# A perceiver layer on one core: probabilities transposed by DMA in cross-attention, context and weight loads on GpSimd's queue

## The chip, the cores and the metric

One Trainium2 chip, one of its cores. The metric is the device time of one execution in microseconds (us). Engines in the profile: PE (TensorE), DVE (VectorE), ACT (ScalarE), POOL (GpSimd), SP (SyncE, which here only issues DMAs); "SPq" and "POOLq" are the instruction queues from which DMAs are issued.

## The reference, cut to what matters

```
def _L0_xattn_ref(ix, iother, W, b):            # ix: layernorm(x), (2, 512, 512); iother: ctx_1024, (2, 8192, 512)
    ex = jnp.einsum('bld,ed->ble', ix, W) + b
    eother = jnp.einsum('bld,ed->ble', iother, W) + b
    scores = jnp.einsum('bld,bmd->blm', ex, eother)
    attn = jax.nn.softmax(scores, axis=-1)
    return jnp.einsum('blm,bmd->bld', attn, iother)
...
x = x + _L0_xattn_ref(_layernorm(x), ctx_1024, W, b)     # cross-attention: the stage that changes
x = x + _L0_attn_ref(_layernorm(x), ...)                 # retention with 16 heads
x = x + _L0_ffn_ref(_layernorm(x), ...)                  # eight experts, two for each token
```

Two batches of 512 queries attend to 8192 context rows of 512 numbers each. All numbers are float32.

## The kernel before, in words

`perceiver_layer` runs three stages one after the other, with a barrier of all engines between them: `cross_attention` (L197), `retention`, `experts`. Only the first changes. Matmuls need more precision than one fp16 number has, so each operand is split in two fp16 halves, hi and lo, and `three` (L70) multiplies hi by hi, hi by lo and lo by hi into one PSUM bank (L72 to L74).

Cross-attention folds W into the queries first (a preamble of some 54 us in the profile). Then it runs over **units**. A unit is one tile of 128 queries against one chunk of 512 context rows. There are 4 query tiles a batch and 16 chunks a batch, so 128 units; the four units of a chunk follow each other. A unit is

- PE, score: 12 matmuls (four pieces of the contraction, three products each) into bank 0 or 1;
- DVE: row maximum (L616), new running maximum (L618), the bias of the exponential (L621) and the drop of the maximum (L624);
- ACT: alpha = exp(drop) (L441), then exp(score + bias) from the bank to `prob` in SBUF, fp32, with the row sums (L444);
- PE: four fp32 transposes of `prob` (128x128 each) into bank 2 or 3 (L716);
- ACT: the hi half of the transposed probabilities, from PSUM to SBUF (L433); DVE: the lo half (L630);
- PE, context: 12 matmuls of the transposed halves with the chunk's rows (bank 4 or 5);
- DVE: the accumulator in SBUF is scaled by alpha and the bank added (L596), likewise the total (L601).

Each chunk arrives twice, as `ctx_t` (columns of the context, for the score) and `ctx_n` (rows, for the context product), 1 MB each, into two buffers that take turns. ACT splits off the hi half (L359, L367), DVE the lo half (L465, L471), one 128x512 piece of each a slot.

Order is written out by hand. `steps` (L268) calls `slot(i, j)` on every engine for the same sequence of slots: j from -2, then eight slots a pair of chunks. In slot j PE does the score of unit j+2, the transposes of unit j+1 and the context of unit j. ACT in slot j: in the first ten slots two pieces of the five 512x512 weight matrices of the next stage (`w_high`), a piece of `ctx_t` (`t_high`), a piece of `ctx_n` (`n_high`), the hi half of unit j+1, alpha and the exponential of unit j+2. DVE in slot j: accumulator and total of unit j-1, weight pieces (`w_low`, L458), `t_low`, `n_low`, the maximum steps of unit j+2, the lo half of unit j+1. The engines run their lists in order and wait for each other by semaphores: a score waits until the exponential two units back has freed its bank, and at a chunk's first unit until all four pieces of `ctx_t` are split; a context waits for the lo half and, at a chunk's first unit, for `n_low`.

SP issues all DMAs of this stage: the folded weight's pieces, x, both chunk loads (`chunk`, L310; a later chunk, `next_chunk`, L313, waits until the chunk two before is wholly split), the five weight matrices (`weight`, L318) between them, and after the last chunk sixteen 256 KB writes of zeros to `disp` in HBM (L341), whose end it awaits (L342) before the barrier. GpSimd only clears `all_ones`, `zeros` and, once the last tile of x is transposed, the accumulator (L349).

In the last pair, `finish` on DVE closes batch 0 (scale, residual, layer norm) between the units of batch 1, and PE adds norm transposes (L160) after the contexts of slots 5 and 7.

Of the kernel before, what the change touches and what calls it, by code (L numbers as in the profile page):

```python
# [15 lines left out]
F16 = mybir.dt.float16  # L16
# [6 lines left out]
P = 128  # L23
# [53 lines left out]
def perceiver_layer(nc, t):  # L77
    ARENA = 29 * 1024
# [118 lines left out]
def cross_attention(nc, t, s, arena):  # L197
# [3 lines left out]
    LT = SEQ_TILES  # L201

# [8 lines left out]
    pt_hi = arena.take([2 * 4, P], F16)  # L211
    pt_lo = arena.take([2 * 4, P], F16)
# [70 lines left out]
    with ExitStack() as ctx:  # L283
# [7 lines left out]
            "score", "cmax", "mnew", "nbias", "drop", "alpha", "prob", "pt_psum", "pt_hi", "pt_lo",  # L291
# [5 lines left out]
        def _(sp):  # L297
# [7 lines left out]
            def rows(name, i):  # L305
                if isinstance(i, int):
                    return t[name][i]
                return t[name][bass.ds(i, 1), :, :, :].rearrange("a p k m -> (a p) k m")

            def chunk(i, parity):  # L310
                sp.dma_start(ctx_t[:, parity, :, :], rows("ctx_t", i)).then_inc(sem[f"ct_in{parity}"], 16)
                sp.dma_start(ctx_n[:, parity, :, :], rows("ctx_n", i)).then_inc(sem[f"cn_in{parity}"], 16)
            def next_chunk(i, parity):  # L313
                for part in ("ct_hi", "ct_lo", "cn_hi", "cn_lo"):
                    sp.wait_ge(sem[part], (2 * i + parity - 1) * KD)
                chunk(2 * i + parity, parity)

            def weight(n):  # L318
                if n == 1:
                    sp.wait_ge(sem["wx_lo"], KD)  # L320
                elif n:
                    sp.wait_ge(sem["w_hi"], KD * (n - 1))
                    sp.wait_ge(sem["w_lo"], KD * (n - 1))
                sp.dma_start(raw_w[:, 1 - n % 2, :, :], t["w5"][n]).then_inc(sem[f"raw_in{n % 2}"], 16)
            chunk(0, 0)
            sp.dma_start(X[:, LT:TILES, :], t["x"][:, LT:TILES, :]).then_inc(sem[f"x_in{LT}"], 16)
            chunk(1, 1)
            weight(0)
            weight(1)
            next_chunk(1, 0)  # L330
            weight(2)
            weight(3)
            next_chunk(1, 1)
            weight(4)
            with sp.Fori(2, PAIRS) as i:
                for parity in range(2):
                    next_chunk(i, parity)
# [6 lines left out]
        @block.gpsimd  # L344
        def _(pool):
            pool.memset(all_ones, 1.0).then_inc(sem["ones"], 1)
            pool.memset(zeros, 0.0).then_inc(sem["zero"], 1)
            pool.wait_ge(sem["xt_psum"], TILES)
            pool.memset(acc[:, :, :], 0.0).then_inc(sem["acc_init"], 1)  # L349

        @block.scalar
        def _(act):
# [67 lines left out]
            def slot(i, j):  # L420
                if isinstance(i, int) and i == 0:
# [13 lines left out]
                v = PAIR * i + j + 2  # L435
                if within(i, j + 2):
                    m, q, new = (j + 2) % 2, (j + 2) % 4, (j + 2) // LT % 2
# [5 lines left out]
                    wait(act, sem["pt_psum"], v - 1)  # L443
# [10 lines left out]
        def _(dve):  # L454
# [131 lines left out]
            def slot(i, j):  # L586
# [17 lines left out]
                if isinstance(i, int) and i == 0:  # L604
                    w_low((j + 2) // 2, j % 2 * 2)
                    w_low((j + 2) // 2, j % 2 * 2 + 1)
                if within(i, j + 2 + LT):
                    t_low(*split_piece(i, j + 2))
                if within(i, j) and within(i, j + LT):
                    n_low(*split_piece(i, j))  # L610
                v = PAIR * i + j + 2
                if within(i, j + 2):
                    m, q, new = (j + 2) % 2, (j + 2) % 4, (j + 2) // LT % 2
                    c = cell(i, j + 2)
# [11 lines left out]
                v = PAIR * i + j + 1  # L626
                if within(i, j + 1):
                    m = (j + 1) % 2
                    dve.wait_ge(sem["pt_hi"], v + 1)
                    dve.scalar_tensor_tensor(out=pt_lo[:, 4 * m:4 * m + 4, :], in0=tp[2 + m][:, :, :],  # L630
                                             scalar=P_SCALE, in1=pt_hi[:, 4 * m:4 * m + 4, :],
                                             op0=ALU.mult, op1=ALU.subtract).then_inc(sem["pt_lo"], 1)
# [7 lines left out]
        def _(pe):  # L640
# [52 lines left out]
            def slot(i, j):  # L693
                v = PAIR * i + j + 2
                if within(i, j + 2):
# [1317 lines left out]
```

## Time and profile before

| | |
|---|---|
| median of three runs | 1366.25 us (1365.06 to 1368.2) |
| profiled execution, its own time | 1369.03 us |
| its span, first to last instruction | 1366.9 us |
| mean granted clock of PE | 0.974 |
| busy: PE, DVE, ACT, POOL | 95%, 71%, 49%, 10% of the span |
| DMA | 172.08 MB, 126 GB/s over the span |

A row of a timeline gives start, duration, engine, line of the kernel, operation, output <- input, count, and in brackets the idle time of the engine before it and what ended that. A row of stretches gives for each engine its busy time and instructions, then PE's granted clock (1.00 is full), the busy share of the 16 DMA engines and what they moved. A busy PE is not PE at its peak, since matmuls are pipelined. Cross-attention takes the time up to about 781 us.

### The profile page before, as it was taken

What the parts mean: (1) busy time and instruction counts of PE and PEld (TensorE: products, weight loads), DVE (VectorE), ACT (ScalarE), POOL (GpSimd) and SP (SyncE); (2) the same over time, 40 slices, a digit from 0 to 9 for tenths busy, and PEclk for the clock granted to TensorE, in tenths of its full rate; (3) what the DMA queues carried; (4) which work ended last, traced back from release to release, by engine and by line L of the source; (5) the groups of instructions that cost most, each with busy time, mean ns of one, the idle gap of its engine ahead of it and who ended that gap; (6) DMA issues with size and microseconds to landing.
All of it is one profiled execution on the core that took longest, in us unless ns stands there. A gap on an engine that the chain in (4) does not pass through costs nothing. (4 is left out here: it accounts for less than half of the span.)

```text
span 1366.9 us, 23772 instructions
## 1 busy us (share of the span) xinstructions
PE 1292.6 (95%) x8014; PEld 716.3 (52%) x8014; DVE 974.8 (71%) x1987; ACT 675.6 (49%) x1411; POOL 135.7 (10%) x112
## 2 busy tenths in 40 slices
PE   7999999999999999999999878877679999999998
PEld 3455555555555555555555434433356666666664
DVE  6597666766676666666667778877888666656667
ACT  4664444444444444444444333343456766676662
POOL 0100000000000000000000045532081000000022
PEclk9999999999999999999999999988789999999999
DMA  7233131212222221313133030000085756566563
GB/s 279 94 123 124 61 123 63 121 70 114 84 100 93 91 107 77 117 67 123 61 125 121 31 137 1 1 1 2 32 305 222 266 222 226 204 231 253 222 214 126
DMA packets 35791, 172.08 MB, mean 126 GB/s; under 512 B 6008, under 2 KB 6520, under 8 KB 18593
## 3 DMA queue, kind: packets, MB, share of 16 engines
q1 hardware_dynamic: 33184, 164.31, 32.1%
q0 software_dynamic: 2560, 7.15, 1.6%
q8 instruction: 29, 0.48, 0.1%
q14 instruction: 18, 0.14, 0.0%
HBM read 158.53 MB, written 14.16 MB: 126 GB/s over the span
## 5 line engine op out<-in xcount | busy, mean ns | idle before, releaser
L72 PE MATMUL bank<-arena_sb 128*128 128x512 f16 (+2 forms) x1840 | 634.6, 345 | 5.1 <-DVE arena_sb L1061 2.5
L74 PE MATMUL bank<-arena_sb 128*128 128x512 f16 (+2 forms) x1840 | 634.5, 345 | 0.0
L73 PE MATMUL bank<-arena_sb 128*128 128x512 f16 (+2 forms) x1840 | 634.5, 345 | 0.0
L74 PEld LDWEIGHTS bank<-arena_sb 128*128 128x128 f16 (+1 forms) x1840 | 180.2, 98 | 156.8
L72 PEld LDWEIGHTS bank<-arena_sb 128*128 128x128 f16 (+1 forms) x1840 | 180.0, 98 | 151.5 <-issue 8.4
L73 PEld LDWEIGHTS bank<-arena_sb 128*128 128x128 f16 (+1 forms) x1840 | 180.1, 98 | 142.8
L433 ACT ACTIVATE arena_sb<-bank 128x512 f16<-128x512 f32 x128 | 76.4, 597 | 310.3 <-PE bank L716 310.2
L596 DVE SCALAR_TENSOR_TENSOR XN_sb<-XN_sb,arena_sb,bank 128x512 f32 (+1 forms) x128 | 95.6, 747 | 123.2 <-PE bank L74 123.2
L1751 DVE SCALAR_TENSOR_TENSOR arena_sb<-arena_sb 128x512 f16<-128x512 f32 x256 | 157.9, 684 | 15.5 <-ACT arena_sb L1610 8.8
L616 DVE TENSOR_REDUCE arena_sb<-bank 128x1 f32<-128x512 f32 x128 | 88.5, 691 | 46.5 <-PE bank L74 46.3
L843 POOL TENSOR_TENSOR arena_sb<-arena_sb 128x256 f32<-128x256 f32 x32 | 35.1, 1126 | 760.5 <-DMA arena_sb<-q_sin 746.1
L630 DVE SCALAR_TENSOR_TENSOR arena_sb<-bank,arena_sb 128x512 f16<-128x512 f32 x128 | 87.5, 684 | 1.1 <-ACT arena_sb L433 1.1
L465 DVE TENSOR_TENSOR arena_sb<-arena_sb 128x512 f16<-128x512 f32 x128 | 87.5, 685 | 0.0
L471 DVE TENSOR_TENSOR arena_sb<-arena_sb 128x512 f16<-128x512 f32 x128 | 87.4, 685 | 0.0
L444 ACT ACTIVATE arena_sb<-bank,arena_sb 128x512 f32<-128x512 f32 x128 | 86.0, 672 | 0.0
L1788 DVE TENSOR_TENSOR arena_sb<-arena_sb 128x1024 f16<-128x1024 f32 x32 | 39.2, 1226 | 62.4 <-ACT arena_sb L1645 61.6
L1618 ACT ACTIVATE arena_sb<-arena_sb 128x512 f16<-128x512 f32 x128 | 70.0, 618 | 25.8 <-PE bank L74 25.8
L1635 ACT ACTIVATE arena_sb<-bank,arena_sb 128x256 f32<-128x256 f32 x128 | 53.2, 471 | 57.0 <-PE bank L74 56.8
L367 ACT ACTIVATE arena_sb<-arena_sb 128x512 f16<-128x512 f32 x128 | 79.0, 620 | 3.3 <-PE bank L74 0.9
L359 ACT ACTIVATE arena_sb<-arena_sb 128x512 f16<-128x512 f32 x128 | 78.7, 617 | 0.0
L716 PE MATMUL bank<-ident_sb,arena_sb 128*128 128x128 f32 x512 | 76.9, 273 | 1.4 <-ACT arena_sb L444 1.3
L716 PEld LDWEIGHTS bank<-ident_sb,arena_sb 128*128 128x128 f32 x512 | 63.9, 141 | 26.3 <-ACT arena_sb L444 2.4
(218 smaller groups left out, 1282.4 us busy)
## 6 DMA issues: line engine op xcount, KB each, us to landing
arena_sb<-fc SPq DMA_DIRECT2D x64, 1024.0 KB, 5.1
arena_sb<-ctx_t SPq DMA_DIRECT2D x32, 1024.0 KB, 4.8
arena_sb<-ctx_n SPq DMA_DIRECT2D x32, 1024.0 KB, 6.8
arena_sb<-w SPq DMA_DIRECT2D x5, 1024.0 KB, 8.8
disp<-arena_sb SPq DMA_DIRECT2D x16, 256.0 KB, 8.8
arena_sb<-disp SPq DMA_DIRECT2D x7, 512.0 KB, 5.7
expert_out<-arena_sb SPq DMA_DIRECT2D x7, 512.0 KB, 3.3
arena_sb<-fc_b SPq DMA_DIRECT2D x8, 256.0 KB, 3.3
```

The source lines that it names most:

```text
L72: pe.matmul(out, left_hi, right_hi, start=first, stop=False)
L73: pe.matmul(out, left_hi, right_lo, start=False, stop=False)
L74: return pe.matmul(out, left_lo, right_hi, start=False, stop=last)
L367: act.activation(n_hi[:, parity * KD + k, :], ctx_n[:, parity, k, :], ACT.Copy)\
L444: act.activation(prob[:, m, :], bank[m][:, :], ACT.Exp, bias=nbias[:, q:q + 1], accum_out=rows[:, q:q + 1]).then_inc(sem["prob"], 1)
L465: dve.tensor_tensor(t_lo[:, parity * KD + k, :], ctx_t[:, parity, k, :], t_hi[:, parity * KD + k, :], ALU.subtract).then_inc(sem["ct_lo"], 1)
L471: dve.tensor_tensor(n_lo[:, parity * KD + k, :], ctx_n[:, parity, k, :], n_hi[:, parity * KD + k, :], ALU.subtract).then_inc(sem["cn_lo"], 1)
L596: dve.scalar_tensor_tensor(out=sums, in0=sums, scalar=alpha[:, q:q + 1], in1=bank[4 + m][:, :], op0=ALU.mult, op1=ALU.add)\
L616: dve.reduce_max(cmax[:, q:q + 1], bank[m][:, :], AX).then_inc(sem["cmax"], 1)
L630: dve.scalar_tensor_tensor(out=pt_lo[:, 4 * m:4 * m + 4, :], in0=tp[2 + m][:, :, :], scalar=P_SCALE, in1=pt_hi[:, 4 * m:4 * m + 4, :], op0 ...
L716: last = pe.transpose(tp[2 + m][:, k, :], prob[:, m, k * P:(k + 1) * P], s["ident"][:, :])
L1751: dve.scalar_tensor_tensor(out=lo[:, par * KD + k, :], in0=raw[:, par, k, :], scalar=W_SCALE, in1=hi[:, par * KD + k, :], op0=ALU.mult, op ...
```

## The change: what it does

- The probabilities are no longer transposed on PE. ACT writes their hi half (scaled) and DVE their lo half side by side into `weighed` (128 x 1024 fp16), untransposed, from `prob` in SBUF; one `dma_start_transpose` a unit, issued by SP, turns the eight 128x128 blocks into one of four turns of `pt` (the count of two in `weighed`, `TURNS` = 4 in `pt`). PE waits for it before the context of the unit.
- Scores, maxima and exponentials run three units ahead of the contexts in place of two (`LEAD` = 3), and `ctx_t` is split one slot earlier.
- The loads of the chunks and of the five weights move from SP's queue to GpSimd's, each issue waiting there as before; chunk 0 waits for the third tile of x, chunk 1 for the second batch of x. SP issues the transposes in the order of the units, then the zero writes.
- The arena of SBUF grows from 29 x 1024 words to 30368.

The diff, cut to its core:

```diff
-    pt_hi = arena.take([2 * 4, P], F16)
-    pt_lo = arena.take([2 * 4, P], F16)
+    weighed = arena.take([2, 2 * CHUNK], F16)
+    pt = arena.take([TURNS * 8, P], F16)
...
-        for j in range(-2, PAIR):
+        for j in range(-LEAD, PAIR):
             slot(0, j)
...
+    def within_turns(i, place):
+        if not within(i, place):
+            return None
+        return 16 * (PAIR // TURNS * i + place // TURNS + 1)
...
         @block.sync
...
-            chunk(0, 0)
             sp.dma_start(X[:, LT:TILES, :], t["x"][:, LT:TILES, :]).then_inc(sem[f"x_in{LT}"], 16)
-            chunk(1, 1)
-            weight(0)
-            weight(1)
-            next_chunk(1, 0)
-            weight(2)
-            weight(3)
-            next_chunk(1, 1)
-            weight(4)
-            with sp.Fori(2, PAIRS) as i:
-                for parity in range(2):
-                    next_chunk(i, parity)
+            for v in range(UNITS):
+                m, turn = v % 2, v % TURNS
+                sp.wait_ge(sem["p_hi"], v + 1)
+                sp.wait_ge(sem["p_lo"], v + 1)
+                wait(sp, sem["av"], v - TURNS + 1)
+                sp.dma_start_transpose(pt[:, 8 * turn:8 * turn + 8, :], weighed[:, m, :])\
+                    .then_inc(sem[f"pt_in{turn}"], 16)
 
             sp.wait_ge(sem["zero"], 1)
             for n in range(EXPERTS * CAP // P):
...
         @block.gpsimd
...
+            def chunk(i):
+                if i >= 2:
+                    for part in ("ct_hi", "ct_lo", "cn_hi", "cn_lo"):
+                        pool.wait_ge(sem[part], (i - 1) * KD)
+                pool.dma_start(ctx_t[:, i % 2, :, :], t["ctx_t"][i]).then_inc(sem[f"ct_in{i % 2}"], 16)
+                pool.dma_start(ctx_n[:, i % 2, :, :], t["ctx_n"][i]).then_inc(sem[f"cn_in{i % 2}"], 16)
...
+            pool.wait_ge(sem["x_in2"], 16)
+            chunk(0)
+            pool.wait_ge(sem[f"x_in{LT}"], 16)
+            chunk(1)
+            weight(0)
+            weight(1)
             pool.wait_ge(sem["xt_psum"], TILES)
             pool.memset(acc[:, :, :], 0.0).then_inc(sem["acc_init"], 1)
+            chunk(2)
+            weight(2)
+            weight(3)
+            chunk(3)
+            weight(4)
+            for i in range(4, BATCH * CHUNKS):
+                chunk(i)
...
         @block.scalar
...
-                if within(i, j + 2 + LT):
-                    t_high(*split_piece(i, j + 2))
+                if within(i, j + LEAD + LT):
+                    t_high(*split_piece(i, j + LEAD))
                 if within(i, j) and within(i, j + LT):
                     n_high(*split_piece(i, j))
-                v = PAIR * i + j + 1
-                if within(i, j + 1):
-                    m = (j + 1) % 2
-                    act.wait_ge(sem["pt_psum"], v + 1)
-                    wait(act, sem["av"], v - 1)
-                    act.activation(pt_hi[:, 4 * m:4 * m + 4, :], tp[2 + m][:, :, :], ACT.Copy,
-                                   scale=P_SCALE).then_inc(sem["pt_hi"], 1)
...
                     act.activation(prob[:, m, :], bank[m][:, :], ACT.Exp, bias=nbias[:, q:q + 1],
                                    accum_out=rows[:, q:q + 1]).then_inc(sem["prob"], 1)
+                    act.wait_ge(sem["prob"], v + 1)
+                    turned = within_turns(i, j + LEAD - 2)
+                    if turned is not None:
+                        act.wait_ge(sem[f"pt_in{(j + LEAD - 2) % TURNS}"], turned)
+                    act.activation(weighed[:, m, 0:CHUNK], prob[:, m, :], ACT.Copy,
+                                   scale=P_SCALE).then_inc(sem["p_hi"], 1)
...
         @block.vector
...
+                v = PAIR * i + j + LEAD - 1
+                if within(i, j + LEAD - 1):
+                    m = (j + LEAD - 1) % 2
+                    dve.wait_ge(sem["p_hi"], v + 1)
+                    dve.scalar_tensor_tensor(out=weighed[:, m, CHUNK:2 * CHUNK], in0=prob[:, m, :],
+                                             scalar=P_SCALE, in1=weighed[:, m, 0:CHUNK],
+                                             op0=ALU.mult, op1=ALU.subtract).then_inc(sem["p_lo"], 1)
+                if isinstance(i, int) and i == 0 and j >= -2:
                     w_low((j + 2) // 2, j % 2 * 2)
...
-                v = PAIR * i + j + 1
-                if within(i, j + 1):
-                    m = (j + 1) % 2
-                    dve.wait_ge(sem["pt_hi"], v + 1)
-                    dve.scalar_tensor_tensor(out=pt_lo[:, 4 * m:4 * m + 4, :], in0=tp[2 + m][:, :, :],
...
         @block.tensor
...
-                    for k in range(CHUNK // P):
-                        last = pe.transpose(tp[2 + m][:, k, :], prob[:, m, k * P:(k + 1) * P],
-                                            s["ident"][:, :])
-                    last.then_inc(sem["pt_psum"], 1)
...
-                    pe.wait_ge(sem["pt_lo"], v + 1)
+                    pe.wait_ge(sem[f"pt_in{turn}"], within_turns(i, j))
                     wait(pe, sem["acc"], v - 1)
                     for k in range(CHUNK // P):
-                        last = three(pe, bank[4 + m][:, :], pt_hi[:, 4 * m + k, :], pt_lo[:, 4 * m + k, :],
+                        last = three(pe, bank[4 + m][:, :], pt[:, 8 * turn + k, :], pt[:, 8 * turn + 4 + k, :],
```

## Rows read from the trace of the kernel before

**Rows 1.** Busy time by stretches: the middle of cross-attention (columns as said above).

```profile
300.00:500.00 200.00, 200.00 (x999) 100.16 (x997) 138.18 (x322) 91.27 (x216) 0.00 (x0) 1.00 0.25 94
```

**Rows 2.** Timeline, PE: from one unit's transposes to the next unit's.

```profile
400.62 0.60 PE L716 MATMUL bank<-ident_sb,arena_sb 128*128 128x128 f32 x4
401.06 0.38 PE L72 MATMUL bank<-arena_sb 128*128 128x512 f16 x1
...
406.24 0.60 PE L716 MATMUL bank<-ident_sb,arena_sb 128*128 128x128 f32 x4
```

**Rows 3.** Who waited for whom, PE, 60 to 800 us (total, times, longest).

```profile
PE bank L716 <- ACT arena_sb L444: 1.3, 1, 1.3
```

**Rows 4.** Timeline, ACT, the same unit: alpha, end of the exponential, a split.

```profile
402.12 0.20 ACT L441 ACTIVATE arena_sb<-arena_sb 128x1 f32<-128x1 f32 x1 [0.27 <-DVE arena_sb L624]
...
402.80 0.19 ACT L444 ACTIVATION_READ_ACCUMULATOR arena_sb<-bank,arena_sb 128x1 f32 x1
402.89 0.62 ACT L359 ACTIVATE arena_sb<-arena_sb 128x512 f16<-128x512 f32 x1
```

**Rows 5.** Timeline, DVE, the same unit: a low half of a context piece.

```profile
405.24 0.69 DVE L471 TENSOR_TENSOR arena_sb<-arena_sb 128x512 f16<-128x512 f32 x1
```

**Rows 6.** Timeline, DVE: first maximum step's end, then one slot with weights.

```profile
57.93 0.15 DVE L624 TENSOR_TENSOR arena_sb<-arena_sb 128x1 f32<-128x1 f32 x1
...
81.84 0.69 DVE L616 TENSOR_REDUCE arena_sb<-bank 128x1 f32<-128x512 f32 x1
...
84.56 1.29 DVE L458 SCALAR_TENSOR_TENSOR w_lo_sb<-arena_sb,w_hi_sb 128x512 f16<-128x512 f32 x2
85.77 0.69 DVE L465 TENSOR_TENSOR arena_sb<-arena_sb 128x512 f16<-128x512 f32 x1
...
86.98 0.68 DVE L616 TENSOR_REDUCE arena_sb<-bank 128x1 f32<-128x512 f32 x1
...
88.08 0.15 DVE L624 TENSOR_TENSOR arena_sb<-arena_sb 128x1 f32<-128x1 f32 x1
```

**Rows 7.** Timeline, PE: transposes of unit 7.

```profile
97.32 0.60 PE L716 MATMUL bank<-ident_sb,arena_sb 128*128 128x128 f32 x4
```

**Rows 8.** Timeline, PE and DVE: end of the last context, DVE's last step.

```profile
775.22 1.04 PE L160 MATMUL bank<-ident_sb,XN_sb 128*128 128x128 f32 x8
...
779.11 0.75 DVE L555 SCALAR_TENSOR_TENSOR X_sb<-XN_sb,arena_sb,X_sb 128x512 f32<-128x512 f32 x1
```

**Rows 9.** Busy time by stretches: PE after the pause between the stages.

```profile
781.00:785.00 4.00, 3.89 (x11) 1.45 (x12) 3.10 (x10) 1.49 (x2) 0.00 (x0) 0.57 0.69 236
```

**Rows 10.** DMA: a queue (packets, MB, share); issues (KB each, median us to landing).

```profile
q0 software_dynamic: 2560, 7.15, 1.6%
...
arena_sb<-ctx_t SPq DMA_DIRECT2D x32, 1024.0 KB, 4.8
...
disp<-arena_sb SPq DMA_DIRECT2D x16, 256.0 KB, 8.8
...
out<-X_sb SPq DMA_DIRECT2D x8, 256.0 KB, 2.1
arena_sb<-wxn SPq DMA_DIRECT2D x4, 256.0 KB, 4.1
...
w_lo_sb<-expert_out,arena_sb POOLq DMA_INDIRECT x8, 3.5
```

**Rows 11.** Busy time by stretches: DMA during the zero writes.

```profile
720.00:722.00 2.00, 2.00 (x13) 1.15 (x12) 1.43 (x3) 0.59 (x1) 0.00 (x0) 1.00 1.06 407
```

**Rows 12.** Timeline, POOL: one indirect DMA issued.

```profile
1334.98 1.00 POOL L1593 DMA_INDIRECT w_lo_sb<-expert_out,arena_sb  x1 [0.30 <-issue]
```

**Rows 13.** Timeline, ACT: chunk 0 split at the start.

```profile
17.73 2.18 ACT L359 ACTIVATE arena_sb<-arena_sb 128x512 f16<-128x512 f32 x4
```

**Rows 14.** Timeline, SP's queue: the zero writes.

```profile
710.62 10.04 SPq L341 DMA_DIRECT2D disp<-arena_sb  x16
```

**Rows 15.** Who waited for whom, SP, 700 to 790 us.

```profile
SPq L283 <- DMA disp<-arena_sb: 8.0, 1, 8.0
```

More of the change, by code:

```diff
@@ L77, in perceiver_layer @@
 def perceiver_layer(nc, t):
-    ARENA = 29 * 1024
+    ARENA = 30368
     with ExitStack() as top:
@@ L201, in cross_attention @@
     LT = SEQ_TILES
+    LEAD = 3
+    TURNS = 4
     raw_w = arena.take([2, KD, D])
@@ L290, in cross_attention @@
             "ct_in0", "ct_in1", "cn_in0", "cn_in1", "ct_hi", "ct_lo", "cn_hi", "cn_lo",
-            "score", "cmax", "mnew", "nbias", "drop", "alpha", "prob", "pt_psum", "pt_hi", "pt_lo",
+            "score", "cmax", "mnew", "nbias", "drop", "alpha", "prob", "p_hi", "p_lo",
+            "pt_in0", "pt_in1", "pt_in2", "pt_in3",
             "av", "acc", "total", "recip", "recip_s", "x1", "zero", "zeroed"]
@@ L347, in _, with weight @@
             pool.memset(zeros, 0.0).then_inc(sem["zero"], 1)
+            def chunk(i):
[4 more added lines that the diff above has]
+                pool.dma_start(ctx_n[:, i % 2, :, :], t["ctx_n"][i]).then_inc(sem[f"cn_in{i % 2}"], 16)
+            def weight(n):
+                if n == 1:
+                    pool.wait_ge(sem["wx_lo"], KD)
+                elif n:
+                    pool.wait_ge(sem["w_hi"], KD * (n - 1))
+                    pool.wait_ge(sem["w_lo"], KD * (n - 1))
+                pool.dma_start(raw_w[:, 1 - n % 2, :, :], t["w5"][n]).then_inc(sem[f"raw_in{n % 2}"], 16)
+            pool.wait_ge(sem["x_in2"], 16)
[4 more added lines that the diff above has]
+            weight(1)
             pool.wait_ge(sem["xt_psum"], TILES)
             pool.memset(acc[:, :, :], 0.0).then_inc(sem["acc_init"], 1)
+            chunk(2)
[5 more added lines that the diff above has]
+                chunk(i)
         @block.scalar
@@ L603, in slot @@
                        .then_inc(sem["total"], 1)
-                if isinstance(i, int) and i == 0:
+                v = PAIR * i + j + LEAD - 1
[5 more added lines that the diff above has]
+                                             op0=ALU.mult, op1=ALU.subtract).then_inc(sem["p_lo"], 1)
+                if isinstance(i, int) and i == 0 and j >= -2:
                     w_low((j + 2) // 2, j % 2 * 2)
                     w_low((j + 2) // 2, j % 2 * 2 + 1)
-                if within(i, j + 2 + LT):
-                    t_low(*split_piece(i, j + 2))
+                if within(i, j + LEAD + LT):
+                    t_low(*split_piece(i, j + LEAD))
                 if within(i, j) and within(i, j + LT):
                     n_low(*split_piece(i, j))
[L611 to L614, printed above, removed]
+                v = PAIR * i + j + LEAD
+                if within(i, j + LEAD):
+                    m, q, new = (j + LEAD) % 2, (j + LEAD) % 4, (j + LEAD) // LT % 2
+                    c = cell(i, j + LEAD)
                     dve.wait_ge(sem["score"], v + 1)
@@ L707, in slot @@
                     last.then_inc(sem["score"], 1)
-                v = PAIR * i + j + 1
-                if within(i, j + 1):
-                    m = (j + 1) % 2
-                    pe.wait_ge(sem["prob"], v + 1)
-                    if isinstance(i, int) and i == 0 and j == -1:
-                        pe.wait_ge(sem["q"], BATCH * KD)
-                    wait(pe, sem["pt_lo"], v - 1)
-                    for k in range(CHUNK // P):
-                        last = pe.transpose(tp[2 + m][:, k, :], prob[:, m, k * P:(k + 1) * P],
-                                            s["ident"][:, :])
-                    last.then_inc(sem["pt_psum"], 1)
                 v = PAIR * i + j
                 if within(i, j):
-                    m, par = j % 2, j // LT % 2
+                    m, par, turn = j % 2, j // LT % 2, j % TURNS
                     if j % LT == 0:
                         pe.wait_ge(sem["cn_lo"], v + KD)
-                    pe.wait_ge(sem["pt_lo"], v + 1)
+                    pe.wait_ge(sem[f"pt_in{turn}"], within_turns(i, j))
                     wait(pe, sem["acc"], v - 1)
                     for k in range(CHUNK // P):
-                        last = three(pe, bank[4 + m][:, :], pt_hi[:, 4 * m + k, :], pt_lo[:, 4 * m + k, :],
+                        last = three(pe, bank[4 + m][:, :], pt[:, 8 * turn + k, :], pt[:, 8 * turn + 4 + k, :],
                                      n_hi[:, par * KD + k, :], n_lo[:, par * KD + k, :],
```

39 lines of the change are left out of this document (9 added, 30 removed).

## The prediction

> **What bounds the kernel now.** I read first the busy time by stretches of time, for the middle of cross-attention [rows 1]. The reader is to see that TensorE (PE) is busy for all 200 us of a 200 us stretch at a granted clock of 1.00, while VectorE (DVE) is busy 69%, ScalarE (ACT) 46% and the DMA engines a quarter. A busy PE need not be at its peak, so I read the order of PE's instructions next [rows 2]: 12 score matmuls, four fp32 transposes of the probabilities, 12 context matmuls, and the next four transposes 5.62 us later. The first context matmul starts 0.44 us after the transposes; the list shows no idle time before any instruction. Of PE's waits between 60 and 800 us one belongs to the units, 1.3 us in all [rows 3]. So the stage is PE's own work: 128 units of 5.617 us. What leaves PE's queue shortens it, until another chain takes over.
>
> **What leaves PE, and what it is worth.** Four transposes a unit, 0.432 us by the starts [rows 2], leave a unit of 5.185 us, that is 2.592 us for each half (score, context). Over 128 units that is 55.3 us, if PE stays the bound throughout. The other edits decide how much of it remains.
>
> **The two conversions.** The fp16 high part moves from PSUM to SBUF on ACT, the low part likewise on DVE. ACT's SBUF conversion has a row, 0.62 us, and so have DVE's two-input operations on SBUF, 0.69 us, one start every 0.60 [rows 4 to 6]. The old ones took 0.60 and 0.68, so the work is the same. The order is new: ACT converts right after the exponential, behind a wait for it, and DVE's low part waits for that, with the splits and the next row maximum queued behind. From the end of the running-maximum step to the high part this is 0.04 + 0.87 (alpha to the end of the accumulator read) + 0.05 + 0.62 + 0.05 = 1.63 us [rows 4]; the hand-overs of 0.05 are estimates. In steady state DVE's loop is then 1.63, low part 0.61, two splits 1.21, maximum and its three small steps 1.25 [rows 6]: 4.70 us, under 5.185. PE hides it.
>
> **The first eleven slots.** Here the cover is gone. In slots -2 to 7 DVE also splits two weight pieces a slot, 1.21 us [rows 6], so its loop is 4.70 + 1.21 = 5.91 us, above 5.185 (5.31 in slots -2 and -1, which have no context-row split). Before, DVE took 5.14 us a slot there (81.84 to 86.98 [rows 6]), under PE's 5.617, since sums, splits and maximum ran without that wait. The first maximum step ends at 58.08 [rows 6]. The tenth after it ends at 58.08 + 2 x 5.31 + 8 x 5.91 = 116.0; 1.63 + 0.61 + 0.69 later, at 118.9, chunk 3 is split and PE may start score 12. Before, score 12 started at 97.32 + 4 x 5.617 - 2.59 = 117.2 [rows 7]. From 118.9 PE has 116 scores and 119 contexts left, 235 x 2.592 = 609.1, and 0.86 (twice four transposes) for the norm transposes in between, so the last context ends at about 728.9; before, it ended at 775.2 [rows 8]. That is **-46.3 us**: 55.3 less 9 lost at the start. Were the start free of loss it would be -55; a pause that also halves the clock, as the wait between the stages does (0.57 for 4 us) [rows 9], would cost 1.5 to 2 us more. I take -46.3.
>
> **The DMA transpose.** 256 KB a unit, SBUF to SBUF, on SP's queue, which no longer carries loads. The trace of before has no DMA transpose. Its landing I bound by the kernel's 256 KB transfers: 2.1 us (output stores) to 8.8 (zero writes queued sixteen deep), and take 4, by the weight loads' 4.1 and the indirect gather's 3.5 [rows 10]. What it must keep: low part ready to context needed is about 11 us (two slots and the score half), and the high part two units later, which waits to overwrite its source, leaves about 8.5. So a landing up to 8.5 costs nothing in the middle; queued behind ACT's wait are the next slot's splits. The other limit is how long one occupies the DMA engines: below, 0.26 MB at the 407 GB/s of the zero writes [rows 11], 0.65 us; above, 1,024 packets of 256 bytes (the row length is my reading of the 128-column blocks), 64 to an engine, each as dear as the mean packet of the indirect queue, 1.6% of 16 x 1366.9 us over 2,560 packets = 0.137 us [rows 10], 8.8 us. Between ends so far apart I take the nearer row, a 256 KB transfer that lands in 4 us in all and so occupies less: under 5.185, hidden. The last unit's context waits for a landing of 4 where about 4.4 are free: 0.5 us at most.
>
> **Loads on GpSimd's queue.** Each chunk's reload is issued when chunk c is wholly split (slot 4c-1), and its first piece is wanted in slot 4c+1, one slot earlier than before. From landing to the next issue the loop is ACT 0.67, one DVE split pair and maximum 2.45, one steady slot 4.70, most of another 3.54: 11.4 us. Four slots are 20.7 us, so a load may take 9.3 us. The load lands in 4.8 from SP [rows 10]; GpSimd's queue adds 3.5 - 2.1 = 1.4 (256 KB indirect gather against the store), with 1.00 us of it spent on the instruction [rows 12], and one transpose ahead of it 0.7: 6.9, hidden with 2.4 to spare. Bounds: 4.8 to 11. At the start chunk 0 now waits for a tile of x and lies behind the other 1 MB of x; ACT took it at 17.73 without a wait [rows 13]. I count 0.5 us (0 to 2). The memset of the accumulator stays ahead of chunk 2 on GpSimd, whose first piece is wanted only in slot 1.
>
> **The zero writes, moved behind 128 transposes.** SP used to issue the 16 zero blocks from 710.62 and ended its wait for them at 720.66 + 8.0 = 728.7, under cover [rows 14, 15]. Now they follow the last transpose. From the start T of the last score: contexts 124 to 127 and a norm transpose end at T + 13.8, and DVE finishes 4.6 us later as before [rows 8], T + 18.4. The last low part is done at T + 6.9, SP's instruction takes perhaps 0.5, and 4.19 MB at 407 GB/s [rows 11] with 2 us to the first byte and the last landing take 12.4: T + 19.8; by the 18.1 us that the block took before, T + 25.5. So 1.4 to 7 us are exposed; I take 2.5, near the low end, since 2 MB of loads shared the 18.1.
>
> **Sum:** -46.3 + 0.5 + 0.5 + 2.5 = -42.8. The profiled execution took 1369.0 us around a span of 1366.9 and would take 1326; the median of the runs shown is 1366.25, 2.8 lower, so I predict 1323.5 us.
>
> **A rule against the change.** The row says four transposes cost PE 0.43 us a unit [rows 2]. The Trainium skill (VectorE: DVE Perf Modes, The three transpose paths) has a full 128x128 bf16 block at 390 ns on TensorE and 1309 ns on the DMA crossbar, and advises TensorE where PSUM will do. If its 1309 ns were the spacing of eight blocks in one transfer, a unit would take an estimated 10.5 us, and the sum would turn from -43 to about +630. No run here shows it.
>
> **Rivals.**
> - *The transpose stream becomes the bound (slower, 0.19).* Place: the DMA engines, once a unit. It decides from 5.185 us of occupation on, and at about 5.55 the gain is gone (60.5 + 128 x 5.55 + 2.6 = 773.5). At the upper bound of 8.8 the stage ends at 60.5 + 1126 + 2.6 = 1189, and the kernel takes about 1780 us. For it: 256-byte pieces, and loads that fill the engines for 5 us of every 20. Against it: the engines are three quarters idle [rows 1]. The rule above is this rival's.
> - *The chunk load becomes the bound (0.15).* From 9.3 us of landing on, each further microsecond lengthens some 30 chunk periods: at 10 us +21, so 1345; at 11 us +51, 1374. For it: a slower queue and transposes in its way. Against: 2.4 us of room. The Trainium skill (DMA: Bandwidth & Descriptors, Issuing engine by pattern) puts simple loads on SyncE's queue, calling that path generally faster; the rows agree in direction, 2.1 against 3.5 us.
> - *DVE and ACT stay the bound after the start (0.04):* if conversions and hand-overs add 0.5 us to the steady loop of 4.70, PE's unit stays near 5.3 and the time is about 1340. The start's 5.91 against 5.185 speaks for it, 69% busy against it.
>
> **How the numbers follow.** Forecast 0.62; the rivals 0.19, 0.15 and 0.04. The forecast's own range is 1314 (no loss at the start) to 1333 (all bounds at their dear end). To hold 8 in 10 the range takes in the load rival up to 11 us and some of the third: 1314 to 1375; most of the transpose rival stays outside. Within 0.2%, 2.7 us, a measurement of this kernel can't tell a change from none. Faster: 0.61 + 0.11 of the load rival + 0.03 of the third = 0.75; slower: 0.19 + 0.03 = 0.22; the rest 0.03.
>
> **What would show it.** Right: PE's units start 5.18 to 5.19 us apart from score 12 on, with no transposes on PE; its pauses before scores 3, 4, 8 and 12 sum to about 10 us and name a DVE split or ACT; transposes land in 3 to 6 us; loads on GpSimd's queue in 6 to 8; SP's zero writes end after DVE's last step. Wrong: PE waiting once a unit for the transposes (first rival), ACT waiting once a chunk for the load (second), or units of 5.3 us with DVE at 90% (third).

## The result, and the profile after

The changed kernel takes 1321.58 us (median of four runs, 1318.3 to 1326.53) against 1367.0 for the kernel before on the same chip, a ratio of 0.967 [0.964, 0.971]. The forecast was 1323.5. The profiled execution took 1318.3 us around a span of 1316.4.

The middle of the stage, in the view of busy time by stretches (busy time and instructions of PE, PEld, DVE, ACT and POOL, then granted clock, DMA share, GB/s) of the changed kernel:

```profile
300.00:500.00 200.00, 200.00 (x928) 90.69 (x927) 147.01 (x348) 97.07 (x231) 9.41 (x18) 1.00 0.56 153
```

PE is still the engine without a gap, as in [rows 1]; DVE is at 74%, and the DMA engines went from a quarter to 56%. A unit has 24 matmuls now: 928 / 24 = 38.7 units in 200 us. Two starts that lie 24 matmuls apart in PE's timeline show the length of a unit, to be held against [rows 2]:

```profile
398.65 0.38 PE L73 MATMUL bank<-arena_sb 128*128 128x512 f16 x1
...
403.83 0.38 PE L73 MATMUL bank<-arena_sb 128*128 128x512 f16 x1
```

They are 5.18 us apart. The next rows show what PE waits for from 50 to 760 us (total, times, longest), and the same pauses in its timeline:

```profile
PE bank L72 <- PEq L111: 7.4, 1, 7.4
PE bank L72 <- DVE arena_sb L476: 5.3, 3, 3.1
...
PE bank L72 <- ACT arena_sb L449: 2.3, 1, 2.3
```

```profile
62.34 0.39 PE L72 MATMUL bank<-arena_sb 128*128 128x512 f16 x1 [2.35 <-ACT arena_sb L449]
...
70.80 0.39 PE L72 MATMUL bank<-arena_sb 128*128 128x512 f16 x1 [3.11 <-DVE arena_sb L476]
...
94.29 0.39 PE L72 MATMUL bank<-arena_sb 128*128 128x512 f16 x1 [0.91 <-DVE arena_sb L476]
...
116.77 0.39 PE L72 MATMUL bank<-arena_sb 128*128 128x512 f16 x1 [1.33 <-DVE arena_sb L476]
```

These are scores 3, 4, 8 and 12, the four that the prediction named, 7.7 us together, and no unit waits after them. What paces them is DVE, seen in the drop, the last of its small steps behind each row maximum:

```profile
55.96 0.15 DVE L642 TENSOR_TENSOR arena_sb<-arena_sb 128x1 f32<-128x1 f32 x1
61.23 0.15 DVE L642 TENSOR_TENSOR arena_sb<-arena_sb 128x1 f32<-128x1 f32 x1
...
66.50 0.15 DVE L642 TENSOR_TENSOR arena_sb<-arena_sb 128x1 f32<-128x1 f32 x1
72.36 0.15 DVE L642 TENSOR_TENSOR arena_sb<-arena_sb 128x1 f32<-128x1 f32 x1
78.24 0.15 DVE L642 TENSOR_TENSOR arena_sb<-arena_sb 128x1 f32<-128x1 f32 x1
...
113.47 0.15 DVE L642 TENSOR_TENSOR arena_sb<-arena_sb 128x1 f32<-128x1 f32 x1
```

Its slots take 5.27 us in slots -2 and -1, then 5.87, against PE's 5.18. In this execution the granted clock falls behind the longest pause, from 1.00 (2.4 GHz) towards half (1.2 GHz), as the stretches show:

```profile
70.00:74.00 4.00, 3.20 (x11) 1.31 (x12) 3.23 (x9) 1.71 (x6) 0.00 (x0) 0.77 0.34 66
74.00:78.00 4.00, 4.00 (x16) 1.68 (x15) 3.85 (x7) 2.16 (x5) 0.53 (x1) 0.81 0.48 82
```

The DMA rows of the stage (issue to landing in the last column), to be read against [rows 10]:

```profile
arena_sb<-ctx_t POOLq DMA_DIRECT2D x32, 1024.0 KB, 5.4
arena_sb<-ctx_n POOLq DMA_DIRECT2D x32, 1024.0 KB, 7.8
...
disp<-arena_sb SPq DMA_DIRECT2D x16, 256.0 KB, 3.1
...
arena_sb<-arena_sb SPq DMA_TRANSPOSE x128, 3.1
```

And between 300 and 700 us, the queue that carries the transposes and nothing else there:

```profile
q1 hardware_dynamic: 81312, 20.19, 27.4%
```

Its 20.19 MB are the data of 77 transposes. That makes 1,056 packets of about 250 bytes a transpose, and 0.274 x 400 / 77 = 1.42 us of all sixteen engines for each. Last comes the end of the stage, on three engines' timelines, with SP's wait for the zero writes (total, times, longest):

```profile
721.21 9.33 SPq L325 DMA_DIRECT2D disp<-arena_sb  x16
726.30 1.04 PE L160 MATMUL bank<-ident_sb,XN_sb 128*128 128x128 f32 x8
730.20 0.75 DVE L566 SCALAR_TENSOR_TENSOR X_sb<-XN_sb,arena_sb,X_sb 128x512 f32<-128x512 f32 x1
734.69 0.58 PE L72 MATMUL bank<-w_hi_sb,xt_hi_sb 128*128 128x512 f16 x1 [7.36 <-PEq L111]
```

```profile
SPq L291 <- DMA disp<-arena_sb: 2.7, 1, 2.7
```

SP's wait for the zero writes behind its 9.33 us of issuing is 2.7 us, so they end at 733.2, 2.3 us after DVE (730.95), and the next stage starts behind them.

**Where the time went.** Score 0 started at 53.61 before and at 52.06 now (the granted clock was 0.57 from 40 to 44 us in the one execution and 1.00 in the other; the changed kernel profiled again gave 54.41). From score 0 to the last context: 721.61 us before, 674.24 now, -47.4. The pause behind it, from the start of the last norm transposes to the next stage's first matmul, was 5.89 and is 8.39, +2.5. Both together are -44.9; with the 1.55 us of score 0 the next stage starts 46.4 us earlier, against 45.4 between the medians. The span differs by 50.5: the stages after this one, which the change doesn't touch, took 585.8 us in that execution of the kernel before and 581.7 in this one, and between 580.3 and 587.1 in the other profiled runs that follow. The granted clock differs with them: 0.95 over these stages where they took up to 584.0 us, 0.94 where they took 585.2 or more. A difference of 2 or 3 us in a whole time can be that, and I read small effects at the place where they arise.

### The profile page after: what moved, and what is told of

Its sections match the earlier page's. It is cut to its first block and busy times, and to the rows that moved or that the text cites. A ratio compares the mean times of both kernels' runs of the same rounds, so it can differ in the third digit from the quotient of the medians.

```text
span 1316.4 us, 22848 instructions
## 1 busy us (share of the span) xinstructions
PE 1235.0 (94%) x7502; PEld 655.4 (50%) x7502; DVE 964.3 (73%) x1987; ACT 677.1 (51%) x1411; POOL 170.8 (13%) x181
## 5 line engine op out<-in xcount | busy, mean ns | idle before, releaser
L446 ACT ACTIVATE arena_sb<-arena_sb 128x1 f32<-128x1 f32 x128 | 26.0, 203 | 322.6 <-DVE arena_sb L642 322.6
L1751 DVE SCALAR_TENSOR_TENSOR arena_sb<-arena_sb 128x512 f16<-128x512 f32 x256 | 158.0, 686 | 17.8 <-ACT arena_sb L1610 11.0
L619 DVE SCALAR_TENSOR_TENSOR arena_sb<-arena_sb 128x512 f16<-128x512 f32 x128 | 88.1, 688 | 19.1 <-ACT arena_sb L455 18.1
L337 POOL DMA_DIRECT2D arena_sb<-ctx_t x32 | 17.1, 534 | 575.5 <-DVE arena_sb L482 563.4
L455 ACT ACTIVATE arena_sb<-arena_sb 128x512 f16<-128x512 f32 x128 | 80.6, 630 | 7.5
L1618 ACT ACTIVATE arena_sb<-arena_sb 128x512 f16<-128x512 f32 x128 | 70.0, 618 | 26.3 <-PE bank L74 26.1
L379 ACT ACTIVATE arena_sb<-arena_sb 128x512 f16<-128x512 f32 x128 | 78.2, 613 | 0.0
L371 ACT ACTIVATE arena_sb<-arena_sb 128x512 f16<-128x512 f32 x128 | 78.2, 613 | 0.0
L1610 ACT ACTIVATE arena_sb<-arena_sb 128x512 f16<-128x512 f32 x128 | 69.9, 622 | 13.4 <-DMA arena_sb<-fc 13.4
```

Of the source, the lines that this page charges most:

```text
L371: act.activation(t_hi[:, parity * KD + k, :], ctx_t[:, parity, k, :], ACT.Copy)\
L455: act.activation(weighed[:, m, 0:CHUNK], prob[:, m, :], ACT.Copy, scale=P_SCALE).then_inc(sem["p_hi"], 1)
L619: dve.scalar_tensor_tensor(out=weighed[:, m, CHUNK:2 * CHUNK], in0=prob[:, m, :], scalar=P_SCALE, in1=weighed[:, m, 0:CHUNK], op0=ALU.mult ...
L1751: dve.scalar_tensor_tensor(out=lo[:, par * KD + k, :], in0=raw[:, par, k, :], scalar=W_SCALE, in1=hi[:, par * KD + k, :], op0=ALU.mult, op ...
```

## The experiments

Twelve kernels ran, four on each of three chips and the kernel before beside them; the changed kernel itself was among the second four. Kernels from different chips are compared by their ratios to the kernel before, and a difference in us between them is rough. Line numbers move by a few lines between kernels. The changed kernel's own:

> The changed kernel itself, as the measure for the runs beside it. Every theory expects its time again, 1318 to 1327 us, a ratio of 0.965 to 0.970 to the kernel before. If it comes out at 1326 or more here, most of what the doubled transposes cost (1331.3 us) is the chip's and not the second transpose's.

It took 1320.88 us (1318.32 to 1324.87), a ratio of 0.967 [0.964, 0.970], the same as before.

**The loads on GpSimd's queue alone**, in the kernel before:

```diff
-                sp.dma_start(ctx_t[:, parity, :, :], rows("ctx_t", i))...
+                pool.dma_start(ctx_t[:, i % 2, :, :], t["ctx_t"][i])...
```

> The kernel before, with one part of the change alone: context and weight loads on GpSimd's queue, PE still transposing. My theory (the gain is PE's 0.43 us of transposes a unit): no change, within 3 us of 1367; PE's units stay 5.62 us apart, ctx_t lands in 5.4 to 6 us. Rival (a good part of the 45 us comes from the move of the loads): 1325 to 1350 us.

It took 1367.45 us against 1367.33, a ratio of 1.000 [0.999, 1.002]; `ctx_t` lands in 5.1 us, a little sooner than expected. The move alone is worth nothing.

**The same move undone in the changed kernel**: the loads written out among the transposes on SP, GpSimd's queue without loads.

```diff
+                if done % LT == LT - 1 and done > 0 and (done + 1) // LT + 2 < BATCH * CHUNKS:
+                    chunk((done + 1) // LT + 2)
```

> The changed kernel with the loads of the context and the weights back on SP's queue, written out among the transposes (a chunk's two loads after the transpose of every fourth unit), GpSimd's queue left empty. My theory: SP's instructions of a unit are one transpose of 1.2 us and at most two loads of 0.7 us in 5.2 us, so the queue they are issued on is worth nothing by itself: 1318 to 1325 us. The rival, that the move to GpSimd's queue is part of the gain, because a load's wait on a conversion would hold up the transposes behind it (or a transpose's wait the loads), expects a loss of 0.5 us or more in each of 32 chunks: 1337 us or more.

It took 1323.47 us, a ratio of 0.968 [0.966, 0.969], with three waits of 6.2 us together up to 130 us and landings of 5.2 and 7.6 us. The rival of a blocked queue is gone: which queue issues the loads doesn't matter here.

**Four fp32 transposes put back on PE**, of the identity tile, beside the DMA's:

```diff
                 if within(i, j):
+                    for k in range(CHUNK // P):
+                        pe.transpose(tp[2 + j % 2][:, k, :], s["ident"][:, :], s["ident"][:, :])
```

> The changed kernel with four fp32 transposes of the identity tile put back into TensorE's stream in every unit, read by nobody and waiting for nobody; the probabilities still go by DMA. My theory is that the gain is those four instructions and nothing else: a unit back at 5.6 us (5.185 + 4 x 0.108), 128 x 0.432 = +55 us less the part that lies in stalls of the start (some 5): 1367 to 1378 us, so no faster than the kernel before and up to 0.8% slower for what the change loses at the stage's end. The rival, that the waits on the probabilities and their halves held TensorE up before and their going made the gain, expects well under half of that: 1322 to 1345 us.

It took 1373.28 us, a ratio of 1.005 [1.004, 1.007] to the kernel before, and 52.4 us more than the changed kernel beside it (1320.88). The stretch of the middle:

```profile
300.00:500.00 200.00, 200.00 (x1000) 100.41 (x998) 134.82 (x322) 90.04 (x215) 9.42 (x18) 1.00 0.49 140
```

A unit has 28 instructions: 1000 / 28 = 35.7 units, 5.60 us each. The gain is those four instructions, and without it the change costs 7 us by the medians. In the profiled runs 5.3 of them lie between score 0 and the next stage's start: the waits of the start that remain (4.1 us), a pause 0.8 longer at the end of the stage, and half a microsecond that I can't place. The rest is no more than the later stages differ between runs.

**The transposes doubled and trebled**, each extra one into a spare place read by nobody, ScalarE waiting for it as for the first:

```diff
+                    for d in range(2):
+                        sp.dma_start_transpose(spare[...], weighed[:, m, :])...
```

> The changed kernel, where from unit 8 on each transpose is issued a second time into space that nothing reads. One occupies the 16 DMA engines about 1.4 us, the loads 1.3 us a unit, so 4.1 of 5.18 us. My theory (transposes are hidden with room): within 3 us of 1321, PE's units 5.18 us apart. Rival (the transposes are close to binding, by landing time or by contention with the loads): units above 5.3 us, 1335 us or more.

> The same with two extra transposes a unit. By occupation three take 4.2 us and the loads 1.3, 5.5 of 5.18 us: my theory gives units of about 5.5 us, 1335 to 1370 us, PE or ACT waiting for transposes. Rival (occupation is not what adds up, since transfers overlap): units of 5.18 us, 1321. Other rival (SP's 1.23 us an instruction, 3.7 us a unit, is the limit): the same 1321.

They took 1331.34 us (0.973 [0.972, 0.975]) and 1433.81 us (1.048 [1.046, 1.049]). The next two rows are the middle with two a unit, then with three:

```profile
300.00:500.00 200.00, 196.42 (x907) 88.10 (x906) 144.95 (x341) 95.02 (x226) 10.47 (x20) 1.00 0.87 200
```

```profile
300.00:500.00 200.00, 169.99 (x773) 73.59 (x771) 123.45 (x290) 81.29 (x192) 8.37 (x16) 1.00 0.97 210
```

Two a unit miss the expectation of no change: the time lies 7 us above its upper end. From score 0 to the last context 681.0 us pass, 6.7 more than in the changed kernel, and the pause behind it is 1.9 longer. In the stretch shown, 907 / 24 gives units of 5.29 us, and in the stage ScalarE waited 29 times for a transpose, up to 3.3 us, while the DMA engines were at 87%. Three a unit stop at 97%, 773 / 24 gives 6.21 us. So the transpose stream becomes the bound where the engines are full, first in single waits, and the one transpose of the change is far from it. The step from two to three was mis-sized because I had added three transposes to the loads' time when alone, 1.3 us a unit; at 97% the loads took about 1.7.

**Two dummy loads of 1 MB ahead of each chunk's**, then one, from chunk 6 on:

```diff
+                if i >= 6:
...
+                    for half in range(2):
+                        pool.dma_start(raw_w[:, half, :, :], t["w5"][half]).then_inc(sem["late"], 16)
```

> The changed kernel with two loads of 1 MB, read by nobody, ahead of each chunk's two on GpSimd's queue from chunk 6 on. My theory has a chunk of the context paced by 11.4 us plus the landing of its first load, against 20.7 us of TensorE, so a threshold at 9.3 us. A second load lands 2.4 us behind the first now (5.4 and 7.8 us), so the chunk's first would land at 10.2 to 11.5 us: 0.9 to 2.2 us a chunk over 26 chunks, +23 to +57 us, 1344 to 1380 us. The rival (the transfers have far more room than that, and only a full set of DMA engines would show) expects within 4 us of the changed kernel.

It took 1384.6 us, a ratio of 1.012 [1.009, 1.015]. The theory holds, but the size is above the range. The rows show one chunk in the run with two: GpSimd's queue, then ScalarE, whose wait is the load's, then GpSimd again:

```profile
410.56 1.05 POOL L341 DMA_DIRECT2D arena_sb<-w  x2 [21.01 <-DVE arena_sb L487]
...
420.90 0.63 ACT L376 ACTIVATE arena_sb<-arena_sb 128x512 f16<-128x512 f32 x1 [3.34 <-DMA arena_sb<-ctx_t]
...
433.49 1.05 POOL L341 DMA_DIRECT2D arena_sb<-w  x2 [20.85 <-DVE arena_sb L487]
```

The load is used 10.34 us after the first issue, as expected, and 12.59 us pass from there to the next issue where the prediction had 11.4. That makes 22.9 us for this chunk, and 23.1 on average. TensorE itself waits in this run for a transpose, once a chunk (44.0 us in 25 waits; a transpose lands in 6.8 us here, in 3.1 in the changed kernel). That isn't what paces the run: from 130 to 700 us no step of the ring from load to splits to next issue waits for a transpose, and ScalarE waits 78.8 us for `ctx_t`. VectorE's timeline shows a part of the 12.59:

```profile
427.17 0.68 DVE L487 TENSOR_TENSOR arena_sb<-arena_sb 128x512 f16<-128x512 f32 x1
427.77 0.68 DVE L639 TENSOR_REDUCE arena_sb<-bank 128x1 f32<-128x512 f32 x1
428.73 0.27 DVE L641 TENSOR_SCALAR arena_sb<-arena_sb 128x1 f32 x1 [0.28 <-DVE arena_sb L639]
...
432.07 0.68 DVE L487 TENSOR_TENSOR arena_sb<-arena_sb 128x512 f16<-128x512 f32 x1
```

The step after the maximum starts 0.96 us behind it, where the prediction's rows have 0.72 (rows 6, from the first pair), and the loop (427.17 to 432.07) is 4.90 us, not 4.70. The 0.72 belongs to the slots that are written out: the changed kernel shows 0.72 in the first pair and in the last, and 0.96 to 1.06 in seven of eight slots of the loop over the pairs between. A later run (the weight splits below) writes two more pairs out, and there the same step follows in 0.72 us and the loop takes 4.67:

```profile
165.50 0.68 DVE L636 TENSOR_REDUCE arena_sb<-bank 128x1 f32<-128x512 f32 x1
166.22 0.27 DVE L638 TENSOR_SCALAR arena_sb<-arena_sb 128x1 f32<-128x1 f32 x1
...
170.17 0.69 DVE L636 TENSOR_REDUCE arena_sb<-bank 128x1 f32<-128x512 f32 x1
```

What in the loop takes the quarter of a microsecond is not shown. And GpSimd's instruction starts 0.74 us after the last split ends (432.75 to 433.49), which I had not counted. So 8.1 us were free for a load, not 9.3. One dummy load tests that number:

> The changed kernel with one load of 1 MB, read by nobody, ahead of each chunk's two from chunk 6 on (two before). My theory as the two loads left it: a chunk is paced by 12.6 us from the first split to the issue of the next loads, not 11.4, and by the landing of its first load, so the landing may take 8.1 us at 20.7 us of TensorE. With one load ahead it lands 7.6 to 8.4 us after the chunk's first issue: just inside or just outside, 0 to 0.3 us a chunk over 26 chunks, 1321 to 1329 us. A threshold at 9.3 us, as the prediction put it, expects 1321 us flat; the rival that the added traffic itself slows the transposes or the loads, in proportion to its bytes, expects half of the loss of two, 1350 to 1355 us.

It took 1323.92 us, a ratio of 0.968 [0.967, 0.970]. `ctx_t` lands 7.1 us after its own issue, 0.5 us behind the dummy's: 7.6 of 8.1, and PE's units show no wait. The loss starts with the second load, not in proportion to the bytes.

**The zero writes.** First all sixteen on GpSimd's queue behind the last chunk's loads:

```diff
-            for n in range(EXPERTS * CAP // P):
-                sp.dma_start(s["disp"][n * P:(n + 1) * P, :], zeros)...
...
+            for n in range(EXPERTS * CAP // P):
+                pool.dma_start(s["disp"][n * P:(n + 1) * P, :], zeros)...
```

> The changed kernel with the 16 zero writes issued by GpSimd after its last chunk load, as early as before the change. My theory (the zero writes behind the last transpose hold the barrier back): the pause between the last context on PE and the next stage's first matmul falls from 8.4 to about 5.9 us, the whole by 2 to 3 us. Rival (the pause is something else, or the writes now delay the last transposes or loads): pause above 7.5 us, or PE waits for transposes at the end, no gain.

It took 1329.2 us, a ratio of 0.971 [0.970, 0.973] against the 0.967 of the changed kernel: a loss where I expected a gain. The pause at the end fell from 8.40 to 5.82 us, as the mechanism said, but one transpose came too late. PE's timeline, and the least, median and greatest length (ns) of SP's transposing instruction:

```profile
689.67 0.60 PE L72 MATMUL bank<-arena_sb 128*128 128x512 f16 x1 [3.98 <-DMA arena_sb<-arena_sb]
```

```profile
L320 SPq DMA_TRANSPOSE arena_sb<-arena_sb x128: 1232/1232/7282, 60.1 to 727.3; - x128
```

The 4 MB burst held SP's transposing instruction for 7.3 us while the DMA engines were full (393 to 404 GB/s from 680 to 688 us), and TensorE waited 3.98 us; the 0.60 us of the matmul behind the wait goes with a granted clock of 0.72 from 688 to 692 us. From score 0 to the last context 680.2 us pass, 6.0 more than in the changed kernel; the other part of the loss lies in the later stages (586.6 us). Second, one write behind each of chunks 8 to 23:

> The changed kernel with the sixteen zero writes of the expert buffer taken off the tail of the transposes: GpSimd issues one behind the loads of each of chunks 8 to 23. My theory: they then lie beside TensorE's work with 0.6 us of the DMA engines each, no transpose waits behind a burst, and the pause at the stage's end falls from 8.4 us to the 4.9 us that it had with the burst on GpSimd's queue: 1316 to 1320 us where the changed kernel takes 1321, 3 to 4 us less. Rival: the pause is set by something else that comes last (the last normalisation, the launch of the next stage), nothing moves, within 1 us. Second rival: each write delays a transpose or a load beyond its room, slower by up to 16 us.

```profile
733.70 0.59 PE L72 MATMUL bank<-w_hi_sb,xt_hi_sb 128*128 128x512 f16 x1 [4.90 <-PEq L111]
```

PE's idle time is 4.9 us in place of 7.4 and no transpose is late (from the last norm transposes to this start 5.94 us, 8.40 in the changed kernel beside it). So 2.5 us are gained there; the 3 to 4 of the expectation held the 8.4 of the one measure against the 4.9 of the other. The whole time, 1320.81 us against 1320.88, doesn't show those 2.5 us: the stages behind took 585.8 us here and 580.3 in the other profiled run. So the gain is shown in the stage, and in the whole time it is not.

**The weight splits one a slot**, over twenty slots, in place of two a slot over ten, on ScalarE as on VectorE. For this the slots of the next two pairs are written out and leave the loop, and chunks 3 and 4 are issued ahead of weights 3 and 4:

```diff
-                if isinstance(i, int) and i == 0 and j >= -2:
-                    w_low((j + 2) // 2, j % 2 * 2)
-                    w_low((j + 2) // 2, j % 2 * 2 + 1)
+                if isinstance(i, int) and -2 <= PAIR * i + j < N_W * KD - 2:
+                    w_low((PAIR * i + j + 2) // KD, (j + 2) % KD)
```

> The changed kernel with the twenty splits of the weight tiles taken one a slot over slots -2 to 17 instead of two a slot over the first ten. My theory: the 6.4 us of waits of TensorE in the start, and the 1.5 us that its half clock costs behind the longest of them, come from a VectorE loop of 5.87 us against 5.185; with one split a slot the loop is 5.27 us, and what stays is the first wait or two: 3 to 6 us less than the changed kernel's 1321, 1315 to 1318 us. Rival: the loop in the start hangs on ScalarE's or the loads' timing, or the slots just move the waits to a later place: 1320 to 1323 us.

```profile
63.59 0.39 PE L72 MATMUL bank<-arena_sb 128*128 128x512 f16 x1 [1.75 <-ACT arena_sb L452]
...
70.84 0.39 PE L72 MATMUL bank<-arena_sb 128*128 128x512 f16 x1 [1.90 <-DVE arena_sb L479]
...
91.91 0.39 PE L72 MATMUL bank<-arena_sb 128*128 128x512 f16 x1 [0.17 <-DVE arena_sb L479]
```

Two long waits are left; four short ones make 0.7 us more. From score 0 (53.91) to the last context (723.20) 669.3 us pass, 5.0 less than in the changed kernel, as expected. A written-out slot with one split takes 5.27 us; in the loop it would take some 5.5 by an estimate from its 4.90 and 0.61 for the split, above PE's 5.18, and part of the loss would have stayed. The pause behind is 8.96 us, 0.6 longer. The median, 1321.16 (1316.5 to 1321.9), ratio 0.965 [0.963, 0.968], misses it: the later stages took 586.9 us in the profiled run, at the slow end of their spread.

**Both together**, the thin zero writes and the spread splits:

> Both at once: the weight splits one a slot, and the zero writes one behind the loads of each of chunks 8 to 23 on GpSimd's queue. My theory adds the two: 3 to 6 us off the start and 2.5 us off the stage's end, where the pause goes to 4.9 us: 1312 to 1317 us. The zero writes by themselves shortened the pause by 2.5 us and left the whole time where it was (1320.8 us); if that was the clock granted later and not chance, the whole gives only the start's part, 1315 to 1318 us.

It took 1315.53 us (1310.21 to 1319.77), a ratio of 0.962 [0.959, 0.966], the lowest median of all. Its interval still touches that of the changed kernel (0.967 [0.964, 0.970] when run again), so that it beats the changed kernel, by some 5 us, is likely and not settled. At its place the gain is plain:

```profile
728.95 0.38 PE L72 MATMUL bank<-w_hi_sb,xt_hi_sb 128*128 128x512 f16 x1 [4.90 <-PEq L111]
```

The next stage starts at 728.95 us, where the changed kernel had 734.69 and 737.02. Counted from score 0 these are 675.2 us against 682.6 in both profiles of the changed kernel: 7.4 less, which is the 5.0 and the 2.5 added.

## Why the prediction came out as it did

- *Four transposes leave PE: 0.432 us a unit.* This was right: a unit takes 5.18 us, and putting them back gives 5.60 and +52.4 us.
- *The conversions cost the same.* This was right: 0.63 and 0.69 us. That PE hides them holds. VectorE's steady loop was put 0.2 us too low, 4.70 for 4.90: the figure fits the slots that are written out (4.67), from which its rows came, and not the loop over the pairs.
- *The start.* The loop of 5.91 is 5.87, the 5.31 is 5.27, and the waits stand before the scores that were named, 7.7 us where about 10 were expected. The missing 2 us are the granted clock: from 70 to 78 us it was 0.77 and 0.81, which stretched PE's work by (0.23 + 0.19) x 4 = 1.7 us. The prediction put such a fall at 1.5 to 2 us on top of the sum. It cost nothing, because VectorE's loop set the start of score 12: in the run with thin zero writes the clock stayed at 1.00 from 60 to 84 us, the four pauses were 9.3 us, and score 12 started 64.68 us after score 0, here 64.71. The first drop ended at 56.1 in place of 58.08, and score 12 started at 116.77, not 118.9, for the same 2 us. -46.3 came out as -47.4. Spreading the splits removes 5.0 us of this loss.
- *The transpose.* It lands in 3.1 us (4 taken) and occupies 1.42 us, between the bounds of 0.65 and 8.8, near the end that was taken. That choice went by a row of another kind of transfer, so that it held was in part luck. The upper bound had nearly the right number of packets and a price six times too high: 1.42 x 16 / 1,056 = 0.022 us a packet, not 0.137. The price of an indirect queue's packet was no guide. The last unit's 0.5 us didn't appear.
- *The rule against the change.* The transposes here take 1.42 us for eight blocks, 0.18 us a block; a second one a unit made units of 5.29 us, and only the third passed TensorE clearly, at 6.21. The Trainium skill (VectorE: DVE Perf Modes, The three transpose paths) gives 1309 ns for a bf16 block on the DMA crossbar; read as a spacing, which would have made a unit 10.5 us by estimate, it doesn't hold for eight fp16 blocks in one transfer in this trace. The advice that the prediction quotes, TensorE where PSUM will do, stands in the section Rules for kernel authors of the same page of the Trainium skill; here, with TensorE without a gap, the four transposes on it cost 0.43 us a unit and the transfer nothing.
- *The loads.* GpSimd's queue lands them in 5.4 us, not 6.9: the queue itself adds 0.3 us (5.1 against 4.8 in the kernel before), where 1.4 were taken, and the transposes 0.3, where 0.7 were. The room, put at 9.3 us, is 8.1 (11.4 was mis-sized, 12.6 measured). The two errors nearly cancel: 2.7 us are to spare, where 2.4 were expected. Chunk 0 was taken at 17.87 us instead of 17.73 [rows 13]: 0.14, not 0.5. The Trainium skill (DMA: Bandwidth & Descriptors, Issuing engine by pattern) prefers SyncE's queue for simple loads: 5.2 us there against 5.4 agrees in direction, and 1323.5 against 1320.9 us shows no clear price for the choice here.
- *The zero writes.* The prediction had +2.5, and the pause grew by 2.5.
- *The sum.* It was -42.8, against -44.9 from score 0 to the next stage and -45.4 between the medians. Of the 2.1 us between -42.8 and -44.9 the start makes 1.1, and the two half microseconds, for chunk 0 and for the last unit, which didn't appear, make 1.0.

## What to carry to other kernels

Where PE has no gap in the stretch that matters, an instruction removed from its stream is worth its own starts' spacing times its count, and moving the work to idle DMA engines costs nothing while they stay well short of full: here one transpose a unit of 1.42 us (56% busy) was free, two (87%) cost about 9 us by the ratios, three (97%) 110. Then look at the two ends of the stage: the work that used to hide beside a longer unit (weight splits) or beside the last units (zero writes) is what the gain gives back. A pause or a slower clock in a stretch that another engine paces need not add to the time: look at what sets the end of the stretch. A burst put beside a stream of small transfers with a deadline can delay the stream, as here, so spread it.

## What was not expected of the hardware

- A 128x1024 fp16 transposing DMA moved its 256 KB in 1,056 packets of about 250 bytes at 0.022 us each, 185 GB/s by all sixteen engines, against 407 for plain writes [rows 11]; its instruction holds SP for 1.23 us, and for up to 7.3 us when a burst of 4 MB is ahead.
- With the DMA engines at 87% transposes were already late by up to 3.3 us, although 13% of their time was free.
- The small step behind VectorE's row maximum starts 0.72 us after it in the slots that are written out, and 0.96 to 1.06 us in most slots of the loop over the pairs.
- The unchanged later stages took 580.3 to 587.1 us in the profiled runs, with a granted clock of 0.95 and 0.94, which hid gains of 2.5 to 5 us that stand plainly at the end of the changed stage.
